# Statistics of x moved to the end of a step, residuals moved behind the roots, x loaded in halves, the second h ahead of the first K

### What is the reference?

```python
xn = layernorm(x)                                # B, T, D = 16, 512, 512
q, k, v = xn @ Wq + bq, xn @ Wk + bk, xn @ Wv + bv
k = where(mask, -inf, k);  v = where(mask, 0, v) # layer 1: k + (1 - mask) * -1e6, v * mask
q = softmax(q, over a head's features);  k = softmax(k, over T)
attn = einsum('bhse,bhsd->bhed', k, v)
y = einsum('bhtd,bhed->bhte', q, attn)
scale, shift = split(silu(cond) @ W_emb + b_emb)
h = layernorm(y) * (1 + scale) + shift
out = x + silu(h) @ W_out + b_out                # x of layer 1 is out of layer 0
```

### Which lines change?

The statistics of x of unit u + 2 are taken on VectorE between the outputs at the end of step u, instead of those of unit u + 1 at the start; the reduction over the mask goes behind the low half of As. On GpSimd the four residuals, which stood in one block at the start of the step, stand behind the root for x and the first roots for y, between the LO parts of x. x is loaded in two halves, each as soon as its two residuals are done. The transpose of the second h is queued ahead of that of the first K.

```diff
-            def load_x(w, side, L, b):
-                n0 = count(sp, 4 * w - 4)
+            def load_x(w, side, L, b, half):
+                n0 = count(sp, 4 * w - 6 + 2 * half)
...
-                    for t in range(NT):
+                    for t in (2 * half, 2 * half + 1):
                         sp.wait_ge(s_store[t], n1)
-                sp.dma_start(xin[side][:, :, :], x_from[L][b]).then_inc(s_x, 16)
+                sp.dma_start(xin[side][:, 2 * half:2 * half + 2, :], x_from[L][b][:, 2 * half:2 * half + 2, :]).then_inc(s_x, 16)
...
-                if N2:
-                    load_x(u + 2, side, *N2)
                 if N:
                     x_move(u + 1, 0, 1 - side)
                     x_move(u + 1, 1, 1 - side)
                     load_mask(u + 1, *N)
+                if N2:
+                    load_x(u + 2, side, *N2, 0)
+                if N:
                     x_move(u + 1, 2, 1 - side)
                     x_move(u + 1, 3, 1 - side)
+                if N2:
+                    load_x(u + 2, side, *N2, 1)
...
                 query_move(u, 0)
-                key_move(u, 0)
                 if Bu:
                     h_move(v, 1)
+                key_move(u, 0)
                 query_move(u, 1)
...
                 if A:
-                    pool.wait_ge(s_x, 16 * (u + 1))
+                    pool.wait_ge(s_x, 32 * u)
...
-                    for t in range(NT):
-                        residual(u, side, t)
                 if N:
                     x_std(u + 1)
                 if Bu:
                     y_std(0)
                 if A and Bu:
                     value_scales()
-                for t in range(NT):
-                    if N:
-                        x_lo(u + 1, t)
-                    if Bu and t < 3:
-                        y_std(t + 1)
-                if Bu:
-                    h_lo(0)
+                if N:
+                    x_lo(u + 1, 0)
+                y_std(1)
+                if N:
+                    x_lo(u + 1, 1)
+                if A:
+                    residual(u, side, 0)
+                y_std(2)
+                if A:
+                    residual(u, side, 1)
+                if N:
+                    x_lo(u + 1, 2)
+                y_std(3)
+                if A:
+                    residual(u, side, 2)
+                if A:
+                    residual(u, side, 3)
+                if N:
+                    x_lo(u + 1, 3)
+                h_lo(0)
...
-                also("start")
-                if N:
-                    x_stats(u + 1, 1 - side, 0)
-                    x_stats(u + 1, 1 - side, 1)
+                if not reused(u, 2):
+                    for t in range(NT):
+                        x_stats(2, 0, t)
+                    x_mean(2)
                 if A:
                     key_max(0)
-                if N:
-                    x_stats(u + 1, 1 - side, 2)
-                    x_stats(u + 1, 1 - side, 3)
-                if N:
-                    x_aggregate(u + 1)
                 attn_lo()
-                if N:
-                    x_variance(u + 1)
+                if A and A[0] == 0 and reused(u, 2):
+                    all_masked(u, u)
                 if A:
                     key_max(1)
...
                 def written(t):
                     output(t)
-                    if N and N[0] == 0 and t == 2:
-                        all_masked(u + 1, u + 1)
+                    if N2 and t:
+                        x_stats(u + 2, side, t - 1)
...
                 written(3)
+                if N2:
+                    x_stats(u + 2, side, 3)
+                    x_mean(u + 2)
```

More of the change, by code:

```diff
@@ L376, in moves @@
                         x_move(1, t, 1)
-                    load_x(2, 0, *N2)
+                    load_x(2, 0, *N2, 0)
+                    load_x(2, 0, *N2, 1)
                     load_mask(1, *N)
@@ L1089, in x_stats @@
                 elif t == 0 or not reused(w, 1):
-                    dve.wait_ge(s_x, 16 * (w + 1))
+                    dve.wait_ge(s_x, 32 * w if reused(w, 1) else 16)
                 nc.vector.bn_stats(xbs[:, t, :], xin[side][:, t, :]).then_inc(dve_xst, 1)
@@ L1116, in all_masked, with step @@
                 ts(nan0[:, 1:2], nan0[:, 0:1], 10.0, 0.0, ALU.mult, ALU.mult).then_inc(dve_kb, 1)
-            def step(u, side, A, Bu, N, extra={}):
+            def step(u, side, A, Bu, N, N2, extra={}):
                 v = u - 1
@@ L1473, in plain_step @@
             def plain_step(u, extra={}):
-                step(u, u % 2, unit(u) if u < 2 * B else None, unit(u - 1) if u else None, unit(u + 1) if u < 2 * B - 1 else None, extra)
+                step(u, u % 2, unit(u) if u < 2 * B else None, unit(u - 1) if u else None, unit(u + 1) if u < 2 * B - 1 else None,
+                     unit(u + 2) if u < 2 * B - 2 else None, extra)
             extras = {4: {"written2": lambda: film_read(1, 0)}, 5: {"written1": film_first, "written2": film_second},
@@ L1485, in _ @@
             with dve.Fori(9, 15) as i:
-                step(2 * i, 0, (1, 2 * i - 16), (1, 2 * i - 17), (1, 2 * i - 15))
-                step(2 * i + 1, 1, (1, 2 * i - 15), (1, 2 * i - 16), (1, 2 * i - 14))
+                step(2 * i, 0, (1, 2 * i - 16), (1, 2 * i - 17), (1, 2 * i - 15), (1, 2 * i - 14))
+                step(2 * i + 1, 1, (1, 2 * i - 15), (1, 2 * i - 16), (1, 2 * i - 14), (1, 2 * i - 13))
             for u in range(30, 32):
```

### Where does the old version spend its time?

How to read it: one execution, slowest core, us unless ns; L and a number is a source line. 1 busy time by engine, 2 the same in 40 slices (tenths; PEclk the granted TensorE clock), 3 DMA queues, 4 the chain that set the end, 5 groups by cost and what they waited for, 6 DMA issues and landing times.

```text
span 1616.4 us, 29082 instructions
## 1 busy us (share of the span) xinstructions
PE 1570.9 (97%) x9442; PEld 796.3 (49%) x9442; DVE 1362.5 (84%) x2588; ACT 815.9 (50%) x1460; POOL 1055.3 (65%) x1089
## 2 busy tenths in 40 slices
PE   7899999999999999999999999999999999999998
PEld 3445444555444554455544455455455555545554
DVE  6988787798888889898879887888888888888876
ACT  4664445444454444655546544445555544455532
POOL 3676666567665566667776766666776667667644
PEclk9999999999999999999999999999999999999999
DMA  9546887578765567656768575767666666766556
GB/s 294 113 110 154 206 176 153 117 177 210 146 134 126 144 150 150 134 141 141 160 163 169 112 157 147 159 141 171 137 147 151 156 162 149 149 151 142 122 113 143
DMA packets 598655, 245.66 MB, mean 152 GB/s; under 512 B 544822, under 2 KB 553030, under 8 KB 598556
## 3 DMA queue, kind: packets, MB, share of 16 engines
q1 hardware_dynamic: 591756, 234.98, 64.9%
q10 hardware_dynamic: 6800, 9.44, 1.8%
HBM read 76.44 MB, written 33.69 MB: 68 GB/s over the span
## 4 chain that ended last, share of the span: by engine, by line
PE 64%; DVE 14%; POOL 7%; issue 5%; DMA 5%; SPq 3%; ACT 2%; DVEq 0%; POOLq 0%; ACTq 0%
PE ps L1566 54%; PE ps L1613 4%; PE ps L1633 4%; DVE yh L1152 2%; POOL qf L481 2%; POOL xr L481 1%; POOL qhl L481 1%; DMA hT<-hhl 1%; DMA x_mid<-xr 1%; DVE yh L1210 1%; SPq L309 1%; DVE khl L1218 1%; DVE ybs L1133 1%; PE ps L1538 1%; POOL hhl L481 1%
## 5 line engine op out<-in xcount | busy, mean ns | idle before, releaser
L1566 PE MATMUL ps<-wsp,xT 128*128 128x512 f16 x3072 | 676.9, 379 | 10.6 <-DVE qf L1183 6.0
L1566 PEld LDWEIGHTS ps<-wsp,xT 128*128 128x128 f16 x3072 | 295.8, 98 | 366.4 <-DVE qf L1183 13.8
L1566 PE MATMUL ps<-xT,wsp 128*128 128x512 f16 x1536 | 353.8, 380 | 2.7 <-DMA xT<-khl 2.7
L1566 PE MATMUL ps<-wsp,hT 128*128 128x512 f16 x1536 | 340.3, 379 | 8.1 <-DMA hT<-hhl 7.2
L481 POOL TENSOR_TENSOR xr<-xin,bo 128x512 f32<-128x512 f32 x128 | 159.9, 1281 | 161.0 <-DMA out<-xr 81.4
L481 POOL TENSOR_TENSOR xh<-xh 128x512 f16<-128x512 f32 x126 | 149.6, 1187 | 147.8 <-ACT xh L697 146.9
L1566 PEld LDWEIGHTS ps<-wsp,hT 128*128 128x128 f16 x1536 | 148.5, 98 | 193.9 <-DMA hT<-hhl 18.2
L705 ACT ACTIVATE kf<-kf,nkmax 128x512 f32<-128x512 f32 x128 | 91.6, 716 | 295.1 <-DVE nkmax L1128 295.0
L1566 PEld LDWEIGHTS ps<-xT,wsp 128*128 128x128 f16 x1536 | 146.6, 98 | 163.0 <-issue 5.6
L481 POOL TENSOR_TENSOR qhl<-qf,qhl 128x512 f16<-128x512 f32 x126 | 149.6, 1187 | 95.1 <-ACT qhl L765 95.1
L481 POOL TENSOR_TENSOR qf<-qf,rq 128x512 f32<-128x512 f32 x128 | 181.2, 1415 | 36.8 <-DVE rq L1198 36.8
(11 more groups left out here) (149 smaller groups left out, 2011.4 us busy)
## 6 DMA issues: line engine op xcount, KB each, us to landing
gb<-film_rows SPq DMA_DIRECT2D x32, 512.0 KB, 4.6
x_mid<-xr SPq DMA_DIRECT2D x64, 256.0 KB, 5.0
xin<-x_mid SPq DMA_DIRECT2D x16, 1024.0 KB, 5.4
out<-xr SPq DMA_DIRECT2D x64, 256.0 KB, 4.5
xin<-in_x SPq DMA_DIRECT2D x15, 1024.0 KB, 5.3
madd<-in_mask_BxS_ik SPq DMA_DIRECT2D x16, 256.0 KB, 3.6
wsp<-in_L_cond_W_emb ACTq DMA_DIRECT2D x4, 1024.0 KB, 5.7
madd<-in_mask_BxSx_fk SPq DMA_DIRECT2D x16, 256.0 KB, 3.4
```

The lines of the kernel that those rows point to most:

```text
L1566: last = mm(ps[:, into, :], stationary(a, k), moving(b, k), start=(n == 0), stop=(n == 11))
```

### How long did it take before?

| | |
|---|---|
| median of 3 runs | 1620.24 us (1618.93 to 1622.17) |
| profiled execution | 1618.59 us, span 1616.4 us |
| TensorE matmuls busy | 1570.9 us, 97% of the span |
| VectorE busy | 1362.5 us, 84% |
| GpSimd busy | 1055.3 us, 65% |
| ScalarE busy | 815.9 us, 50% |
| granted TensorE clock | 0.999 of full speed |

### What happened to the run time?

The kernel needs nearly the same time, 0.42% less.

The changed kernel took 1614.08 us as a median of 11 runs (1608.51 to 1618.67), the kernel before 1618.93 us as a median of 11 runs next to them. The ratio on record is 0.9958, with a 95% interval of 0.9946 to 0.9970, which is 6.8 us faster.

What follows compares the result with a forecast made beforehand. TensorE was taken to bound the kernel where the change acts, leaving only waits before layer 1's steady steps to win: 1620.2 - 7 - 2 = 1611, with 1 us held back: 1612 us, range 1606 to 1619 us.

Steps and rivals of the forecast that it cites:

- less 1 us: Over the whole kernel: 1 us of the gain held back for waits that only move on to a later bank.
- The bound: Layer 1's steady steps: TensorE is busy for the whole of every 100 us, so only waits in earlier steps can shrink.
- The wait ahead of y: TensorE ahead of the y matmuls: low half of As comes sooner, so about 7 of 10.3 us of waits go.
- The two pairs of statistics: VectorE ahead of As's low half: 1.28 us of statistics, after a 1.79 us mask wait, make it late; TensorE idles 1.04 us.
- four statistics a step now fall between the outputs, where VectorE waits for TensorE anyway: VectorE at the end of a step: the statistics' work stays but falls into existing waits between the outputs.
- The waits for h and for query banks: TensorE's waits, 13.2 us together: earlier standard deviations and the second h queued ahead of a K gain 2 us.
- The way to a slower kernel: Residuals between low halves of x and first h push each of 19 late h and query banks: adds 23.5 us, 1636 us.
- Halves of x: Loading x in halves adds one transfer a step and should cost TensorE nothing.

### Why the prediction came out right in its time and wrong in one step

**The main cause.** The largest part of the gain comes from the reduction over the mask. Between the outputs VectorE waited for GpSimd's mask in 14 steps, 32.0 us in all, and the low half of As, which TensorE needs for y, came late behind it. Moved behind that low half, it makes the kernel 0.75% faster where the statistics of x stand at the start of a step (ratio to the kernel before from 0.9971 to 0.9896, about 12 us), and 1.06% where they stand at the end (1.0064 to 0.9958, about 17 us). Alone in the kernel before it gives 0.9942 (0.9921 to 0.9964), as much as the whole change. It is not all that the gain needs: with the residuals alone put back as a block ahead of the roots the ratio is 0.9998. What the change does outside VectorE (roots ahead of the residuals, halves of x, order of the queue) adds 0.3% to the kernel before (0.9971) and 0.46% to the kernel with that reduction moved (0.9942 to 0.9896); the move of the statistics takes 0.62% away again (0.9896 to 0.9958). The Trainium skill, "TensorE: Matmul & The Clock Gate", section "Architectural detail: the array is 16× 32×32, not 1× 128×128", says that VectorE takes its instructions strictly first in, first out; the trace agrees: 1.79 us of waiting for the mask pushed back everything behind it, and TensorE stood still for 1.04 us ahead of y.

**The time.** Forecast were 1612 us in a range of 1606 to 1619 us; measured were 1614.08 us, ratio 0.9958 (0.9946 to 0.9970). The nearness is in part luck. The forecast was a sum of two gains, 7 and 2 us, less 1 us; measured were gains of about 17 us (0.9896, the kernel with the statistics of x left at the start of a step) and a loss of about 10 us, which was not in the sum. The bound held: TensorE was full in the steady steps of layer 1 before and after (100.00 of 100 us), and the gain lies in the steps before them.

**The wait ahead of y: about 7 of 10.3 us were to go.** 5.8 us went (10.3 to 4.5 us in the traces). The cause was read rightly from one instance as far as the wait for the mask goes: the low half of As came late behind it. The two pairs of statistics were counted to it as well, and were not what made it late: with the mask's reduction moved alone, all statistics left in place, the wait fell to 2.1 us. Six waits of 0.87 to 1.26 us, one in each of six steps between 493 and 743 us, shrank to a single one of 0.58 us.

**The step that failed: "four statistics a step now fall between the outputs, where VectorE waits for TensorE anyway".** The statistics were to cost nothing at their new place, and their move to be part of the gain. It is a loss: it costs 0.62% with the mask's reduction moved (0.9896 to 0.9958, about 10 us) and 0.93% without (0.9971 to 1.0064, about 15 us). Two of the four statistics and the aggregation stood behind the first K, while ScalarE made the high half of As; VectorE had to wait there in any case. Its wait for that half is 20.2 us with the statistics at the start and 57.4 us with them at the end. What was taken out of this gap went ahead of the first K, on the way to that same half of As. The gaps between the outputs took in only part of the work: VectorE's wait for output banks is 34.7 us in the change, 52.5 us before and 60.2 us with only the statistics put back, while four statistics of 0.68 us a step come to some 80 us. With the statistics alone put back the kernel took 1604.87 us, about 10 us less than the change by the ratios. The prediction counted the statistics as part of what made As late, and did not ask what VectorE would do there without them.

The traces show only a part of these 10 us. From the first y matmul to the last one the kernel before takes 1506.3 us, with the mask's reduction moved alone 1498.5 us, with the whole change but the statistics 1495.6 us (89.9 to 1585.5), and with the statistics moved as well, as in the change, 1498.8 us (88.0 to 1586.8). The order is that of the ratios, but the statistics cost 3.2 us there and not 10. The two profiled executions are only 3.6 us apart (1611.40 and 1607.81 us) where the medians are 9.2 us apart; the one lies 2.7 us below the median of its kernel, the other 2.9 us above. Where the other 6 us lie is not shown.

**The waits for h and for query banks: 2 us of 13.2 were to go.** 1.6 us went, but as the sum of two larger parts. Query banks fell from 6.0 to 0.6 us, since GpSimd makes the roots of y ahead of the residuals: VectorE's wait for them fell from 21.5 to 1.3 us. With the residuals put back as a block it was 17.9 us, query banks cost 5.7 us, and the ratio was 0.9998 (0.9984 to 1.0011). So within the change the place of the residuals behind the roots is worth about 0.4% (6.5 us), more than the 2 us that were given to it. It has a price that the prediction did not count: the residuals now run beside VectorE's product of h, which takes 1192 ns as a mean and took 951 ns with the residuals as a block, 31 us more over the kernel; a residual takes 1462 instead of 1280 ns. VectorE's busy time as a whole is 14.3 us higher. The wait for h rose from 7.2 to 11.0 us instead of falling. The second h now stands at a place in the queue, third transpose behind the second half of x, where an issue takes up to 5.22 us; with the first K put back there that K takes up to 4.18 us, the longest issue of h is 2.30 us and the wait 8.4 us, but the time is the same (ratio 0.9962, 0.9948 to 0.9976). That it is the half of x that holds up the queue was not tried by itself.

**The way to a slower kernel: a residual pushes the first h and each late bank, 1636 us.** It did not happen: waits for query banks fell to 0.6 us with the residuals behind the roots. The wait for h did rise, by 3.8 us, of which 2.6 us went with the first K put back ahead of the second h. The slower kernel that lay near was another: the change without its move of the mask's reduction takes 1630.77 us (ratio 1.0064), with 21.1 us of waits ahead of y.

**Halves of x.** No cost to TensorE was forecast. By themselves they were not tried. Half a load lands in 4.1 us where the whole took 5.3 us. The Trainium skill, "Perfetto Trace Analysis", section "DMA Optimizations", says that splitting transfers may let the whole task end sooner where the DMA engines are mostly idle; here their busy share is 0.63 to 0.75 in stretches of 100 us from 100 to 1500 us, and no run shows a gain from the halves alone.

### What carries over to other kernels?

Work that stands in a gap where an engine has to wait in any case costs nothing there; before it is moved out, look at what the engine will do there instead, and at what stands behind its new place. When a change moves several things on one in-order engine, price each by the wait that it stands ahead of: here the move of one reduction of 0.69 us, which waited 32.0 us in all, was worth more than that of four statistics a step, which waited for nothing. And a change that is faster as a whole can hold a part that costs more than the gain; two runs, each with one part put back, found it here.

### What did the runs show of the hardware that was not expected?

- The issue of a transposing DMA of h, 1.24 us as a median, took 3.4 to 5.2 us in five cases, each the third transpose behind the second half of a load of x. In the stretches of the longest two (205 to 215 us and 808 to 822 us) the DMA engines' busy share, as the profile gives it, was 1.18 and 1.03; in the same stretches of the kernel before it was 0.85 and 0.72.
- A product of two tiles on VectorE (128x512, f32) took 951 ns as a mean with the residuals in one block on GpSimd and 1192 ns with them spread behind the roots; the residual itself, a sum of 128x512 in f32 on GpSimd, 1280 and 1462 ns. The median of the product rose from 687 to 1010 ns.
- The first y matmul comes at 88.0 to 93.1 us, by kernel and execution. TensorE's granted clock fell below 2.4 GHz ahead of it: in the execution of before it was 0.83 of full speed as a mean from 20 to 30 us, after TensorE had been busy for 3.54 of the first 10 us and 9.93 of the next; after the change it was 0.87 from 60 to 70 us, where TensorE was busy for 6.94 of 10 us; with both of VectorE's moves undone, and with the mask's reduction moved alone, it was 0.95 over the whole first 100 us. Such means lie between the levels of 2.4 and 1.2 GHz. It fell later too: with the mask's reduction put back it was 0.97 from 700 to 800 us, after TensorE had been busy for 94.70 of the 100 us before. Of that kernel, the runs with a mean clock of 0.991 to 0.993 took 1634 to 1636 us and those with 0.995 to 0.997 took 1626.7 to 1627.5 us. So its ratio of 1.0064 holds some of this; even its faster runs are slower than the median of before beside them, 1622.15 us, and from the first to the last y matmul it takes 1515.0 us against 1505.0 us with the statistics put back as well. Whether the spread of one kernel from run to run lies in its start is not shown, as each kernel has one trace.
